# Two-layer gated cross-attention block: the second layer's values are multiplied by its output matrix ahead of the loop

## The chip, the cores and the metric

One core of one Trainium2 chip. The metric is device microseconds of one execution of the program. Engines: TensorE (PE, with its weight loads as PEld), VectorE (DVE), ScalarE (ACT), GpSimd (POOL) and SyncE (SP), which issues nearly all DMAs from one in-order queue.

## What is computed

Sixteen batches of 256 rows by 256 columns (x) pass two layers. Each layer has a cross-attention over 77 context rows and a feed-forward part, each added to x through a gate tanh(g). All values are f32.

```python
x = x + tanh(g_xattn[0]) * L0_xattn(layernorm(x), ctx, ctx, mask)     # 16 heads of 16
x = x + tanh(g_ffn[0])   * L0_ffn(layernorm(x))                       # fp4-quantised, hidden 704
x = x + tanh(g_xattn[1]) * L1_xattn(layernorm(x), ctx, ctx, lens)     # 16 heads of 64, rope
x = x + tanh(g_ffn[1])   * L1_ffn(layernorm(x))                       # butterflies, hidden 1024

def L1_xattn(query, key, value, lens):
    q, k, v = (layer_norm(query) @ Wq + bq), (layer_norm(key) @ Wk + bk), (layer_norm(value) @ Wv + bv)
    scores = rope(q) @ rope(k).T / 8, with -inf where the key's index >= lens[b]
    out = softmax(scores) @ v                                          # per head: 256x77 @ 77x64
    return concat_heads(out) @ Wo + bo                                 # 256x1024 @ 1024x256
```

The change rests on an identity: for each head h, softmax_h @ v_h @ Wo_h = softmax_h @ (v_h @ Wo_h), and v_h @ Wo_h depends on the batch's context alone.

## The kernel before

**Preparation.** It loads and transforms the weights (the fp4 quantisation of three matrices, the butterflies folded into two dense matrices) and projects keys and values of both layers for all batches at once (16 x 77 = 1232 context rows, ten tiles of 128). Keys and values go to DRAM scratch, from which the loop loads them a batch at a time. Pieces of it are written as words of a list: `v1_n` is the value projection of context tile n (n from 0 to 9), two units of 128x512 in the score banks Sc (a ring of four banks of psA), copied by ScalarE to a ring of three SBUF slots, stored by SP. `k1_n` is a quarter of a key group.

**The loop.** Each engine has its own written order of steps (ORDER_PE, ORDER_DVE, ORDER_ACT, ORDER_POOL, ORDER_SP at the end of the file). `b_s0:1` means step b_s0 of the batch one behind the newest. Steps named a_ belong to layer 0, b_ to layer 1. Three batches are in flight. BEGIN_PE and its fellows write out the preparation together with the first steps of batches 0 and 1. An engine executes its list strictly in order; between engines there are semaphores.

**Steps of one turn** that the text names: a_st, a_nm (statistics of x and its normalising; between them POOL's power for the reciprocal root), a_T (transposes), a_q (queries), a_s0 and a_s1 (scores of the two row halves), a_pt, a_o, a_y; a_fT, a_gu0 to a_gu3 (gate and up matrices, four quarters), a_hq, a_he, a_hr (fp4 quantisation of the hidden values on VectorE), a_hT, a_d; b_T, b_q0 to b_q3, b_s0, b_s1 (scores), b_m0 and b_m1 (the softmax's sum), POOL's b_n0 and b_n1 (its division), b_pt0 to b_pt7 (the probabilities' transposes, four heads each: 77 columns to a transpose, 32 in all), b_o0 to b_o3 (probabilities by values, one matmul a head, two heads in the two column halves), b_oT (ScalarE's copies of them), b_y0 and b_y1 (the output matrix, eight matmuls of 256 columns each), b_fT, b_e0 to b_e3, b_c0 and b_c1 (feed-forward; its residual ends the batch).

An f32 matmul appears as two MATMUL records, a transpose as one. psB has four banks A0, A1, B0, B1; a_T and a_q use A0 and A1, b_pt and b_y use B0 and B1, b_q, b_o and all scores the four banks of psA. DMAs of SP in a turn: a_k (kp), a_x (xa), b_k (kr, lrow), b_v (one load of v), a_v (twelve small loads of v0), b_y (the output store).

## Time and profile before

| | us |
|---|---|
| three runs, median (lowest to highest) | 1385.72 (1380.14 to 1388.91) |
| the profiled execution, its time | 1379.8 |
| its span, first to last instruction | 1377.7 |
| TensorE busy in the span | 1290.1 (94%) |
| VectorE busy | 1048.0 (76%) |
| ScalarE busy | 495.2 (36%) |
| POOL busy | 325.7 (24%) |
| DMA moved | 52.92 MB, mean 38 GB/s |

Busy time is the union of an engine's instructions. Matmuls are pipelined, so the mean duration of one is longer than its distance to the next; what one costs in a row of many is the group's busy time over its count. The DMA traffic lies almost wholly in the first 210 us.

### The profile page before, as it was taken

The numbers are of one execution on the slowest core, as the hardware profiler recorded it, in microseconds if no ns is written. First come the engines' busy times: TensorE is split into PE (matmuls) and PEld (weight loads), VectorE is DVE, ScalarE is ACT, GpSimd is POOL, SyncE is SP. The second block draws the span as 40 slices with busy tenths as digits, with TensorE's granted clock in tenths as the row PEclk, the third lists the DMA queues.
The fourth block names the chain that finished last, engine by engine and source line by source line (L and its number), as shares of the span: only waits on it lengthen the run. The fifth ranks groups of instructions, "written<-read, shape, count | busy, mean of one in ns | idle before, by whom it ended". The sixth has DMA issues, their size and how long they took to land.

```text
span 1377.7 us, 24032 instructions
## 1 busy us (share of the span) xinstructions
PE 1290.1 (94%) x8852; PEld 977.3 (71%) x8852; DVE 1048.0 (76%) x2022; ACT 495.2 (36%) x900; POOL 325.7 (24%) x297
## 2 busy tenths in 40 slices
...
GB/s 210 210 61 188 119 133 22 13 1 43 1 41 0 40 1 30 11 30 11 22 19 0 41 0 41 0 41 0 41 0 40 1 30 11 30 11 17 10 9 8
DMA packets 95571, 52.92 MB, mean 38 GB/s; under 512 B 66321, under 2 KB 90177, under 8 KB 95282
## 3 DMA queue, kind: packets, MB, share of 16 engines
...
## 4 chain that ended last, share of the span: by engine, by line
PE 76%; DVE 6%; DMA 5%; ACT 5%; issue 4%; SPq 2%; POOL 1%; DVEq 0%; ACTq 0%; POOLq 0%
PE psB L863 45%; PE psA L863 23%; PE psB L866 7%; ACT AR L649 3%; DMA xa<-in_x 2%; DVE sm L1514 1%; ACT AR L774 1%; DMA scr_v<-v 1%; PE psA L866 1%; DMA xb<-in_L_xattn_W_v 1%; DMA kp<-scr_k 1%; DMA scr_v<-xb 1%; DVE xb L1520 1%; DVE nm L1503 0%; POOL AR L614 0%
## 5 line engine op out<-in xcount | busy, mean ns | idle before, releaser
L614 POOL TENSOR_TENSOR AR<-AR,rl 128x1232 f32<-128x1232 f32 x64 | 143.3, 2248 | 611.1 <-DVE rl L1516 611.1
L649 ACT ACTIVATE AR<-psB 77x512 f32<-77x512 f32 (+2 forms) x256 | 134.9, 565 | 174.6 <-PE psB L866 137.9
L866 PE MATMUL psB<-ident,AR 128*77 128x128 f32 (+2 forms) x1024 | 149.6, 285 | 29.2 <-ACT AR L649 11.6
L866 PEld LDWEIGHTS psB<-ident,AR 128*77 128x77 f32 (+2 forms) x1024 | 112.5, 145 | 77.8 <-ACT AR L649 35.6
L863 PE MATMUL psB<-wo,AR 128*128 128x256 f32 x640 | 149.0, 384 | 1.8
L863 PEld LDWEIGHTS psB<-wo,AR 128*128 128x128 f32 x640 | 117.9, 190 | 22.7 <-ACT AR L649 5.1
L863 PE MATMUL psB<-AR,wexp 128*128 128x256 f32 x512 | 120.9, 386 | 0.7 <-ACT AR L649 0.7
L808 ACT ACTIVATE AR<-psB 128x352 f32<-128x352 f32 x64 | 29.6, 463 | 255.0 <-PE psB L863 255.0
L774 ACT ACTIVATE AR<-AR 128x1232 f32<-128x1232 f32 x64 | 78.8, 1230 | 115.2 <-DVE AR L1505 114.9
L863 PE MATMUL psB<-wcon,AR 128*128 128x256 f32 x512 | 117.3, 382 | 1.3 <-ACT AR L842 0.9
L863 PE MATMUL psA<-xT_b,wq 128*128 128x256 f32 x512 | 113.2, 379 | 0.0
L1503 DVE TENSOR_REDUCE nm<-psA 128x16 f32<-128x1232 f32 x64 | 91.1, 1423 | 24.7 <-PE psA L863 24.7
L1643 DVE SCALAR_TENSOR_TENSOR AR<-psA,bq,rope 128x256 f32<-128x256 f32 x256 | 104.7, 475 | 6.4 <-PE psA L863 5.6
L863 PEld LDWEIGHTS psB<-wcon,AR 128*128 128x128 f32 x512 | 95.9, 190 | 18.5 <-ACT AR L842 3.7
L863 PEld LDWEIGHTS psB<-AR,wexp 128*128 128x128 f32 x512 | 97.1, 194 | 15.8 <-ACT AR L649 1.1
L863 PEld LDWEIGHTS psA<-xT_b,wq 128*128 128x128 f32 x512 | 100.3, 196 | 10.3 <-issue 0.2
L1514 DVE TENSOR_REDUCE sm<-AR 128x16 f32<-128x1232 f32 x64 | 91.5, 1430 | 4.1 <-ACT AR L774 4.0
L863 PE MATMUL psB<-wd_T,AR 128*128 128x256 f32 (+1 forms) x384 | 94.3, 387 | 0.0
L1505 DVE TENSOR_TENSOR AR<-psA,nm 128x1232 f32<-128x1232 f32 x64 | 92.2, 1441 | 2.2
L863 PE MATMUL psB<-wg_T,xT_a 128*128 128x352 f32 x256 | 89.3, 472 | 1.4 <-DVE AR L1588 0.7
L863 PE MATMUL psB<-wu_T,xT_a 128*128 128x352 f32 x256 | 87.4, 464 | 0.0
L863 PEld LDWEIGHTS psB<-wd_T,AR 128*128 128x128 f32 (+1 forms) x384 | 70.2, 189 | 19.0 <-issue 10.6
...
## 6 DMA issues: line engine op xcount, KB each, us to landing
...
xa<-in_x SPq DMA_DIRECT2D x16, 256.0 KB, 3.0
out<-XB SPq DMA_DIRECT2D x16, 256.0 KB, 2.2
scr_v<-v SPq DMA_DIRECT2D x12, 256.0 KB, 3.4
kp<-scr_k SPq DMA_DIRECT2D x16, 154.0 KB, 2.9
scr_v<-xb SPq DMA_DIRECT2D x6, 256.0 KB, 2.9
```

What stands on the lines that cost most here:

```text
L614: nc.gpsimd.tensor_tensor(p_[t], p_[t], bc(rl[:, t, :].rearrange("p (r h) -> p r h", r=4), 3, K), ALU.mult).then_inc(s.pn, 1)
L649: nc.scalar.activation(dst, src, ACT.Copy).then_inc(s, 1)
L774: nc.scalar.activation(p_(t), p_(t), ACT.Exp).then_inc(s.p, 1)
L808: nc.scalar.activation(th[:, n % 2, :], A0[:, 0:HB], ACT.Tanh, scale=0.5).then_inc(a.th, 1)
L863: return nc.tensor.matmul(out_, lhsT, rhs, start=start, stop=stop, skip_group_check=True)
L866: return nc.tensor.transpose(out_, in_, ident[0:rows, 0:rows])
L1503: st.did(V.tensor_reduce(out=m4, axis=AX_X, op=ALU.max, negate=True, in_=scores4))
L1505: V.tensor_tensor(p_[t], scores4, bc(m4, 3, K), ALU.add).then_inc(s.sub, 1)
L1514: st.did(V.tensor_reduce(out=sm[:, t, :].rearrange("p (r h) -> p r h", r=4), in_=p_[t], axis=AX_X, op=ALU.add))
L1520: V.scalar_tensor_tensor(out=dst, in0=bank[:, 0:D], scalar=tg[:, gate:gate + 1], in1=src, op0=ALU.mult, op1=ALU.add).then_inc(done, 1)
L1643: last = V.scalar_tensor_tensor(out=rt[:, g % 2, f], in0=Sc[g][:, e * S:(e + 1) * S], scalar=bq1[:, g, e:e + 1], in1=rope[:, r, :], op0=AL ...
```

## The change

The values' projection is followed in the preparation by the product with wo1, for all batches and heads. `v1_n` has now 41 pieces: piece n projects the values of a head pair m for two context tiles, transposed (64 rows to a head), and multiplies those of the piece before by the head's 64 rows of wo1 (four matmuls of 64 rows by 256 columns, in two row halves). The result, 16 heads x 16 batches x 77 rows x 256 columns, goes to a scratch of 20.2 MB through a ring of four SBUF slots (vo_ring). ScalarE copies one unit of 128x256 and two of 128x512 a piece.

In the loop the probabilities of a row half are taken as one row of 1232 values, filled with zeros to 1280, and transposed in ten blocks of 128 (b_pt0 to b_pt5, two or four blocks each). b_y then sums ten matmuls of the blocks against vw, the batch's product rows in the same order. b_o and b_oT are gone. b_v loads vw in 25 DMAs of up to 128 rows of 1 KB, after the b_y1 of the batch before. a_T and a_q of batches from 2 on use the score banks Sc[0] and Sc[1]. a_gu reads its own copy xT_f. The written orders of all engines are new: in the loop a_gu3 stands ahead of b_c1 and a_gu2 ahead of b_c0, a_hT0 and a_d0 stand between the b_pt, and SP's list begins with a_x and a_v, then a_k. The quantisation of the three weight matrices is done in two halves each, k1_ring has two slots instead of three, and some small loads have semaphores of their own.

```diff
+NV = M1 * 5
+VT, VO = 3, 4
+FLAT = 1280
+V1_LOADS = 16 * 25
+PT1 = ((0, 4), (4, 8), (8, 10))
 ROW = 320
 NCH = 4 * ROW // P
 V_LOADS = 16 * 12
@@ -44,7 +49,7 @@
 RT = B * K - (NT - 1) * P
 KB = 4
 USES = {"kT": 5, "k0": 8, "v0": 5, "kN": 5, "bc": 8, "uT": 4, "g": 4, "dC": 4, "uA": 8, "uB": 8, "dB": 4, "dA": 4, "u": 4,
-        "uC": 6, "d": 3, **{f"v1_{n}": 2 for n in range(10)}}
+        "uC": 6, "d": 3, "v1_0": 1, **{f"v1_{n}": 3 for n in range(1, 40)}, "v1_40": 2}
...
-        ptB = area(12128, (H, S))[0:K]
-        pbf = area(16224, (T, H * K))
+        ptB = area(12128, (FLAT // P, S))
+        pbf = area(14688, (T, FLAT))
         gT = area(25344, (MF, S))
-        oT1 = area(18688, (M1, S))
+        vw = area(17248, (FLAT // P, D))
+        xT_b = area(19808, (C, S))
+        xT_f = area(5632, (C, S))
...
-        scr_v1 = nc.dram_tensor("scr_v1", (B, K, H1), F32, kind="Internal").ap()
+        scr_v1 = nc.dram_tensor("scr_v1", (H, B, K, D), F32, kind="Internal").ap()
...
+        def first_banks(i):
+            return (A0, A1) if isinstance(i, int) and i < 2 else (Sc[0], Sc[1])
+
+        def head_place(h):
+            return 4 * (h % 4) + h // 4
+
+        def values_out(r, units):
+            return sum(2 if u // 2 // M1 == 4 else 1 for u in range(units) if u % VO == r)
...
             def v1o(n):
                 def piece():
-                    flat = scr_v1.rearrange("b k d -> (b k) d")
-                    for h in range(2):
-                        u = 2 * n + h
-                        sp.wait_ge(pre_ev, E[f"v1_{n}"] + h + 1)
-                        sp.dma_start(flat[n * P:n * P + rows_of(n), 512 * h:512 * (h + 1)],
-                                     v1_ring[u % 3][0:rows_of(n), :]).then_inc(v1_done[u % 3], 16)
+                    k, m = (n - 1) // M1, (n - 1) % M1
+                    for e in range(2):
+                        u = 2 * (n - 1) + e
+                        sp.wait_ge(pre_ev, E[f"v1_{n}"] + (1 if n < NV else 0) + e + 1)
+                        flat = scr_v1[head_place(2 * m + e)].rearrange("b k d -> (b k) d")
+                        src = vo_ring[u % VO].rearrange("p (t n) -> p t n", t=2)
+                        if k < 4:
+                            sp.dma_start(flat[2 * k * P:(2 * k + 2) * P].rearrange("(t p) n -> p t n", p=P), src).then_inc(v1_done[u % VO], 16)
+                        else:
+                            sp.dma_start(flat[2 * k * P:(2 * k + 1) * P], src[:, 0, :]).then_inc(v1_done[u % VO], 16)
+                            sp.dma_start(flat[(2 * k + 1) * P:B * K], src[0:RT, 1, :]).then_inc(v1_done[u % VO], 16)
...
-                        sp.wait_ge(v1_done[r], 16 * ring_turns(20, r))
+                    for r in range(VO):
+                        sp.wait_ge(v1_done[r], 16 * values_out(r, 2 * NV))
+                    sp.wait_ge(pre_ev, E["end"])
+                    sp.wait_ge(k1_ps, 16)
                 else:
-                    sp.wait_ge(b.ot_ps, G * j)
-                sp.dma_start(v1[0:K, :, :].rearrange("k h n -> k (h n)"), scr_v1[j]).then_inc(b.v_in, 16)
+                    sp.wait_ge(b.y_ps, T * j)
+                for h in range(H):
+                    k = 0
+                    while k < K:
+                        m, p = (h * K + k) // P, (h * K + k) % P
+                        n = min(K - k, P - p)
+                        sp.dma_start(vw[p:p + n, m, :], scr_v1[h, j, k:k + n, :]).then_inc(b.v_in, 16)
+                        k += n
...
+                    at = E[f"v1_{n}"]
+                    if n < NV:
+                        w = rows_of(2 * (n // M1)) + rows_of(2 * (n // M1) + 1)
+                        if n == 2:
+                            for r in range(3):
+                                act.wait_ge(k0_done[r], 16 * ring_turns(8, r))
+                        copy(vt_ring[n % VT][:, 0:w], turn(at)[:, 0:w], pre_ev)
+                        at += 1
+                    if n:
+                        rows = rows_of(2 * ((n - 1) // M1) + 1)
+                        for e in range(2):
+                            u = 2 * (n - 1) + e
+                            bank = turn(at + e)
+                            if u >= VO:
+                                act.wait_ge(v1_done[u % VO], 16 * values_out(u % VO, u))
+                            if rows == P:
+                                copy(vo_ring[u % VO], bank[:, :], pre_ev)
+                            else:
+                                nc.scalar.activation(vo_ring[u % VO][:, 0:D], bank[:, 0:D], ACT.Copy)
+                                copy(vo_ring[u % VO][0:rows, D:2 * D], bank[0:rows, D:2 * D], pre_ev)
...
-                    rows = rows_of(n)
+                    at = E[f"v1_{n}"]
                     if n == 0:
                         pe.wait_ge(ld_kv1, 32)
-                        pe.wait_ge(pre_ev, E["kN"] + 5)
-                    for h in range(2):
-                        bank = turn(E[f"v1_{n}"] + h)
+                    if n < NV:
+                        k, m = n // M1, n % M1
+                        w = rows_of(2 * k) + rows_of(2 * k + 1)
+                        if m == 0:
+                            pe.wait_ge(pre_ev, E["kN"] + k + 1)
+                        bank = turn(at)
                         for c in range(C):
-                            last = mm(bank[0:rows, :], cT_n[:, c, n * P:n * P + rows], wv1[:, c, 512 * h:512 * (h + 1)], c == 0, c == C - 1)
+                            last = mm(bank[:, 0:w], wv1[:, c, m * P:(m + 1) * P], cT_n[:, c, 2 * k * P:2 * k * P + w], c == 0, c == C - 1)
                         last.then_inc(pre_ps, 1)
+                        at += 1
+                    if n:
+                        k, m = (n - 1) // M1, (n - 1) % M1
+                        if n == 1:
+                            pe.wait_ge(ld_wo1, 16)
+                        pe.wait_ge(pre_ev, E[f"v1_{n - 1}"] + 1)
+                        banks = turn(at), turn(at + 1)
+                        for i in range(2):
+                            rows = rows_of(2 * k + i)
+                            for e in range(2):
+                                last = mm(banks[e][0:rows, i * D:(i + 1) * D], vt_ring[(n - 1) % VT][64 * e:64 * e + 64, i * P:i * P + rows],
+                                          wo1[64 * e:64 * e + 64, m, :], True, True)
+                        last.then_inc(pre_ps, 2)
...
+                elif isinstance(i, int) and i == 1:
+                    pe.wait_ge(a.h, 4)
                 else:
-                    pe.wait_ge(a.h, 4 * i)
-                x_T(xn_a, A0).then_inc(a.T_ps, 1)
+                    pe.wait_ge(b.sub, T * i - T)
+                x_T(xn_a, first_banks(i)[0]).then_inc(a.T_ps, 1)
...
                         pe.wait_ge(a.x2, T * i + 1)
-                    elif not isinstance(i, int) or i < B - 1:
-                        pe.wait_ge(a.xT, i + 2)
-                        pe.wait_ge(a.qT, i + 2)
+                    else:
+                        pe.wait_ge(a.h, 4 * i + 4)
+                        if isinstance(i, int) and i == 0:
+                            pe.wait_ge(a.xT, 2)
+                            pe.wait_ge(a.qT, 2)
...
             def b_pt(n):
+                t, (m0, m1) = n // len(PT1), PT1[n % len(PT1)]
+
                 def piece(j):
                     if n == 0:
                         pe.wait_ge(b.y, T * j + T)
-                    pt_group(b, pbf, n % T, [QH * h + n // T for h in range(4)], n, B0, B1, j)
-                return piece
-
-            def b_o(g):
-                def piece(j):
-                    pe.wait_ge(b.pt, 8 * j + 2 * g + 2)
-                    if g == 0:
-                        pe.wait_ge(b.sub, T * j + T)
-                        pe.wait_ge(b.v_in, 16 * j + 16)
-                    for m in range(2):
-                        for e in range(2):
-                            h = 4 * g + 2 * m + e
-                            last = mm(Sc[g][64 * e:64 * e + 64, m * S:(m + 1) * S], v1[0:K, h, :], ptB[:, h, :], True, True)
-                    last.then_inc(b.ot_ps, 1)
+                    pe.wait_ge(b.pn, T * j + t + 1)
+                    if n >= 2:
+                        pe.wait_ge(b.pt, 6 * j + n - 1)
+                    for m in range(m0, m1):
+                        last = tr((B0, B1)[n % 2][:, (m - m0) * P:(m - m0 + 1) * P], pbf[:, t, m * P:(m + 1) * P])
+                    last.then_inc(b.pt_ps, 1)
                 return piece
 
             def b_y(t):
                 def piece(j):
-                    pe.wait_ge(b.pt, 8 * j + 8)
-                    for m in range(M1):
-                        if m % 2 == 0:
-                            pe.wait_ge(b.ot, G * j + m // 2 + 1)
-                        last = mm((B0, B1)[t][:, 0:D], oT1[:, m, t * P:(t + 1) * P], wo1[:, m, :], m == 0, m == M1 - 1)
+                    pe.wait_ge(b.pt, 6 * j + 5 + t)
+                    if t == 0:
+                        pe.wait_ge(b.v_in, V1_LOADS * j + V1_LOADS)
+                    for m in range(FLAT // P):
+                        rows = min(P, H * K - m * P)
+                        last = mm((B0, B1)[t][:, 0:D], ptB[0:rows, m, t * P:(t + 1) * P], vw[0:rows, m, :], m == 0, m == FLAT // P - 1)
...
-                    quant(pre, flat, flat, raw_e[:, 0:size], raw_y[:, 0:size], size // BLK, P, pre_q)
+                    size //= 2
+                    quant(pre, flat[:, 0:size], flat[:, 0:size], raw_e[:, 0:size], raw_y[:, 0:size], size // BLK, P, pre.sem)
+                    pre.n += 1
+                    pre.sync()
+                    quant(pre, flat[:, size:2 * size], flat[:, size:2 * size], raw_e[:, 0:size], raw_y[:, 0:size], size // BLK, P, pre_q)
...
 ORDER_PE = (
-    "b_o1:2 b_pt6:2 b_pt7:2 a_T:0 b_o2:2 a_q:0 b_o3:2 a_hT0:1 a_s0:0 b_y0:2 a_d0:1 a_s1:0 a_hT1:1 b_y1:2 a_d1:1 "
+    "b_pt1:2 a_hT0:1 b_pt2:2 a_d0:1 b_pt3:2 b_pt4:2 a_T:0 b_pt5:2 a_q:0 a_s0:0 b_y0:2 a_s1:0 a_hT1:1 b_y1:2 a_d1:1 "
     "a_pt0:0 a_pt1:0 a_o:0 b_fT:2 a_y0:0 a_y1:0 b_T:1 b_e0:2 b_q0:1 b_q1:1 b_q2:1 b_q3:1 a_fT:0 b_e1:2 a_gu0:0 "
-    "b_e2:2 b_e3:2 a_gu1:0 b_s0:1 b_c0:2 b_s1:1 a_gu2:0 b_c1:2 a_gu3:0 b_pt0:1 b_pt1:1 b_pt2:1 b_pt3:1 b_o0:1 "
-    "b_pt4:1 b_pt5:1 ")
+    "b_e2:2 a_gu1:0 b_e3:2 b_s0:1 a_gu2:0 b_c0:2 b_s1:1 a_gu3:0 b_c1:2 b_pt0:1 ")
...
 ORDER_DVE = (
-    "a_st:0 a_gu3:1 a_nm:0 a_hr0:1 a_hq1:1 a_he1:1 a_s0:0 a_hr1:1 a_d0:1 b_y0:2 a_s1:0 a_m0:0 b_y1:2 a_m1:0 a_d1:1 "
-    "b_fst:2 b_st:1 b_fnm:2 b_nm:1 a_y0:0 a_y1:0 a_fst:0 a_fnm:0 a_fe:0 a_fr:0 b_q0:1 b_q1:1 b_q2:1 a_gu0:0 b_q3:1 "
-    "a_gu1:0 b_s0:1 b_c0:2 b_m0:1 b_s1:1 a_gu2:0 b_m1:1 b_c1:2 a_hq0:0 a_he0:0 ")
+    "b_m1:2 a_st:0 a_nm:0 a_hq1:1 a_he1:1 a_hr1:1 a_s0:0 a_d0:1 b_y0:2 a_s1:0 a_m0:0 a_m1:0 b_y1:2 a_d1:1 b_fst:2 "
+    "b_st:1 b_fnm:2 b_nm:1 a_y0:0 a_y1:0 a_fst:0 a_fnm:0 a_fe:0 a_fr:0 b_q0:1 b_q1:1 b_q2:1 a_gu0:0 b_q3:1 a_gu1:0 "
+    "a_hq0:0 b_s0:1 a_gu2:0 a_he0:0 b_c0:2 b_m0:1 b_s1:1 a_hr0:0 b_c1:2 a_gu3:0 ")
...
 ORDER_SP = (
-    "a_k:0 a_x:0 b_k:1 b_v:1 a_v:0 b_y:2 ")
+    "a_x:0 a_v:0 a_k:0 b_v:1 b_k:1 b_y:2 ")
```

The other hunks (semaphores, ring places, ScalarE's copies that follow these steps, BEGIN lists, ORDER_ACT and ORDER_POOL) follow from these.

## Rows read from the trace of the kernel before

**Rows 1.** page, part 1: busy us of each engine (share of the span), instructions

```profile
PE 1290.1 (94%) x8852; PEld 977.3 (71%) x8852; DVE 1048.0 (76%) x2022; ACT 495.2 (36%) x900; POOL 325.7 (24%) x297
```

**Rows 2.** windows: busy us of PE, PEld, DVE, ACT, POOL; clock, DMA share, GB/s

```profile
0.00:209.60 209.60, 182.44 (x821) 123.15 (x821) 157.17 (x337) 75.30 (x150) 18.74 (x18) 0.96 0.59 152
282.00:355.00 73.00, 70.73 (x523) 54.53 (x521) 58.83 (x111) 27.46 (x50) 19.98 (x18) 1.00 0.09 21
```

**Rows 3.** instructions on tile XB: duration min/median/max, first and last start

```profile
L866 PE MATMUL psA<-ident,XB x64: 272/273/473, 209.6 to 1301.1; 128*128 128x128 f32 x64
```

**Rows 4.** groups by line and form, TensorE: busy us, mean ns, idle before

```profile
L863 PE MATMUL psB<-wo,AR 128*128 128x256 f32 x640 | 149.0, 384 | 1.8
...
L866 PE MATMUL psB<-ident,AR 128*77 128x128 f32 x512 | 73.0, 287 | 10.0 <-ACT AR L649 3.5 <-POOL AR L614 3.5 <-DVE XB L1520 2.9
L863 PE MATMUL psA<-AR,v 77*64 77x256 f32 x512 | 70.6, 399 | 0.0
```

**Rows 5.** groups by line and form, VectorE: busy us, mean ns, idle before

```profile
L1503 DVE TENSOR_REDUCE nm<-psA 128x16 f32<-128x1232 f32 x64 | 91.1, 1423 | 24.7 <-PE psA L863 24.7
...
L1326 DVE TENSOR_TENSOR AR<-AR 128x704 f32<-128x704 f32 x32 | 28.5, 892 | 1.1
```

**Rows 6.** timeline of one turn: start us, us, engine, line [idle before]

```profile
523.17 0.31 PE L863 MATMUL psA<-lrow,onesb 1*128 1x308 bf16 x4
...
536.82 1.35 PE L863 MATMUL psB<-wg_T,xT_a 128*128 128x352 f32 x4
...
537.12 0.48 DVE L1520 SCALAR_TENSOR_TENSOR XB<-psB,tg,XB 128x256 f32<-128x256 f32 x1
...
538.86 0.58 SPq L517 DMA_DIRECT2D kp<-scr_k  x1
...
539.18 1.04 PE L866 MATMUL psB<-ident,AR 128*77 128x128 f32 x8
...
539.62 0.47 SPq L509 DMA_DIRECT2D xa<-in_x  x1
...
542.54 0.75 DVE L1484 BATCH_NORM_STATS2 st_a<-xa 128x6 f32<-128x256 f32 x2 [0.41 <-DMA xa<-in_x]
...
545.79 0.65 PE L866 MATMUL psB<-ident,xn_a 128*128 128x128 f32 x4
...
547.39 2.00 PE L863 MATMUL psB<-xT_a,wq 128*128 128x256 f32 x8
...
549.42 0.60 ACT L768 ACTIVATE qT<-psB 128x512 f32<-128x512 f32 x1 [0.87 <-PE psB L863]
...
550.33 0.87 PE L866 MATMUL psB<-ident,AR 128*128 128x128 f32 x6
...
551.10 0.70 PE L863 MATMUL psA<-maskneg,identb 128*128 128x308 bf16 x4
...
551.24 5.99 SPq L536 DMA_DIRECT2D v<-scr_v  x12
...
556.02 2.95 PE L863 MATMUL psB<-wd_T,AR 128*128 128x256 f32 x12
...
568.08 1.09 PE L866 MATMUL psB<-ident,AR 128*128 128x128 f32 x8 [0.68 <-DVE xb L1520]
```

**Rows 7.** page, part 6, DMA issues: KB each, us to landing

```profile
scr_v<-v SPq DMA_DIRECT2D x12, 256.0 KB, 3.4
kp<-scr_k SPq DMA_DIRECT2D x16, 154.0 KB, 2.9
```

**Rows 8.** timeline of TensorE where b_o first runs

```profile
249.77 1.08 PE L863 MATMUL psA<-AR,v 77*64 77x256 f32 x8
...
250.79 0.66 PE L866 MATMUL psB<-ident,AR 128*77 128x128 f32 x4
```

**Rows 9.** windows of 5 us in the first turn after the preparation

```profile
220.00:225.00 5.00, 2.61 (x52) 2.64 (x56) 4.72 (x12) 0.00 (x0) 1.93 (x3) 0.61 0.00 0
...
240.00:245.00 5.00, 3.07 (x12) 1.64 (x10) 3.35 (x7) 2.17 (x3) 1.80 (x1) 1.00 0.00 0
```

More of the change, by code:

```diff
@@ L541, in b_k @@
                 if isinstance(j, int) and j == 0:
[L542 to L543 removed]
+                    for r in range(2):
+                        sp.wait_ge(k1_done[r], 16 * 8)
                     sp.wait_ge(len_out, 16)
@@ L800, in a_fT @@
                 act.wait_ge(a.fT_ps, i + 1)
-                copy(xT_a[:, :, :], A0[:, :].rearrange("p (c n) -> p c n", c=C), a.fT)
+                copy(xT_f[:, :, :], halves(A0), a.fT)
             def a_gu(n):
@@ L1285, in _ @@
                           **{f"b_q{g}": b_q(g) for g in range(G)}, **{f"b_s{t}": b_s(t) for t in both},
-                          **{f"b_pt{n}": b_pt(n) for n in range(8)}, **{f"b_o{g}": b_o(g) for g in range(G)},
+                          **{f"b_pt{n}": b_pt(n) for n in range(6)},
                           **{f"b_y{t}": b_y(t) for t in both},
@@ L1690 @@
 BEGIN_PE = (
[5 rows of a table removed]
[L1696 removed]
[4 rows of a table removed]
[L1701 removed]
[5 rows of a table removed]
[6 rows of a table added]
+BEGIN_ACT = (
[5 rows of a table added]
+BEGIN_DVE = (
[5 rows of a table added]
 BEGIN_POOL = (
[L1708 removed]
+    "a_st kv a_n0 a_n1 a_fst a_st@1 a_n0@1 a_n1@1 adds b_st a_fst@1 b_r0 b_r1")
 BEGIN_SP = (
[L1710 to L1712 removed]
[4 rows of a table added]
+    "row b_k")
 ORDER_PE = (
[1 row of a table removed]
[1 row of a table added]
     "a_pt0:0 a_pt1:0 a_o:0 b_fT:2 a_y0:0 a_y1:0 b_T:1 b_e0:2 b_q0:1 b_q1:1 b_q2:1 b_q3:1 a_fT:0 b_e1:2 a_gu0:0 "
[2 rows of a table removed]
[1 row of a table added]
 ORDER_DVE = (
[3 rows of a table removed]
[3 rows of a table added]
 ORDER_ACT = (
[L1724 to L1726 removed]
+    "b_s1:2 a_gu3:1 b_pt0:2 b_pt1:2 a_hT0:1 b_pt2:2 b_pt3:2 b_pt4:2 a_T:0 a_q:0 b_pt5:2 a_s0:0 a_hT1:1 a_s1:0 "
+    "a_pt0:0 a_pt1:0 a_oT:0 b_fT:2 b_T:1 a_fT:0 b_e0:2 b_e1:2 a_gu0:0 b_e2:2 a_gu1:0 b_e3:2 a_gu2:0 b_s0:1 ")
 ORDER_POOL = (
[L1728 removed]
+    "b_r2:2 b_r3:2 b_n0:2 b_n1:2 a_st:0 a_n0:0 a_n1:0 b_fst:2 b_st:1 a_fst:0 b_r0:1 b_r1:1 ")
 ORDER_SP = (
[L1730 removed]
+    "a_x:0 a_v:0 a_k:0 b_v:1 b_k:1 b_y:2 ")
 _INS = ["x", "ctx_1024", "_lenS2", "mask_1x1xSxS2_bk0", "g_xattn", "g_ffn",
```

109 lines of the change are left out of this document (43 added, 66 removed), and 34 rows, old and new, of tables (BEGIN_ACT, BEGIN_DVE, BEGIN_PE, BEGIN_SP).

## The prediction

> **What bounds the kernel now.** I read the page's busy times first, then the windows by stage, then the timeline of one turn of the loop. TensorE is busy 94% of the span [rows 1]. The windows show three stages [rows 2, 3]: a preparation up to the first b_T (the first transposes of XB, at 209.6 us; TensorE busy 182.4 of it), 15 turns from the first b_T to the last ((1301.1 - 209.6) / 15 = 72.8 us a turn), and a tail of 77 us. In a turn TensorE is busy 70.7 of 73 us and VectorE 58.8. So TensorE's queue sets the turn. The reader should see how little slack it has now, because this decides what removed work is worth: every chain through the other engines is at present covered by TensorE work, and some of the cover is what the change removes.
>
> **What it removes in a turn.** b_pt has 32 transposes, b_o 16 matmuls in two column halves, b_y 16 matmuls. By form they are busy 73.0, 70.6 us and, of the 640 records at 0.233 us on wo, b_y's 512 [rows 4]; per batch 4.6, 4.4 and 7.4 us, together 16.4. In their place come 20 transposes (20 x 0.143 = 2.9, or 2.6 at the rate of 8 in 1.04 us [rows 6]) and 20 matmuls of 256 columns (two records each, 40 x 0.233 = 9.3). TensorE does 11.9 to 12.2 us, 4.2 to 4.5 less; the waits of TensorE for ScalarE between the 32 transposes, 3.5 + 3.5 + 2.9 us over the run, are 0.6 a batch more. I take 4.65. Over 15 turns that would be 70 us. ScalarE loses six of twelve copies; it is far from a bound.
>
> **What of it reaches the end.** I lay the new written order over the measured turn, from b_s0 (523.17) to a_pt0 (568.08): 44.9 us [rows 6]. Outside this stretch the order of steps and their waits stay nearly as they are. It has three parts.
>
> (i) From b_s0 to the residual of b_c1 on VectorE (537.12): 13.95 us now. The new order has a_gu3 before b_c1, which is 2.4 us of TensorE more (536.82 to 539.18), so 16.2 to 16.3. VectorE's own list between the two agrees: two tops of two passes over 1232 columns (4 x 1.43), one total of one (1.4, and 0.25 for the reciprocal), a quantisation of 704 columns (four full passes of 0.89 and two of 0.53), a_gu (two of 0.52), a residual (0.48), 13.5 us, and some 0.3 between them, without a gap after b_s0's 2.1 [rows 5]. The small terms are from the same view. Both engines arrive together.
>
> (ii) From that residual to the next a_s0 (551.10): 13.98 us now. Here a chain runs that no reordering of TensorE shortens: the output store is issued, then xa is fetched behind it in SP's queue, lands (542.54), VectorE's statistics, POOL's power, VectorE's normalising, a_T (545.79), ScalarE's copy, a_q (547.39), ScalarE's qT (549.42, 0.60 long), a_s0 [rows 6]. a_x moves from second to first in SP's turn, 0.76 us earlier (539.62 against 538.86). So residual to a_T takes 8.67 - 0.76 = 7.9; a_T to a_q with nothing between but one b_pt 1.4 (the copy starts 0.7 behind a_T and takes 0.6); a_q to a_s0 2.03 + 0.60 + 0.07 = 2.7. Together 12.0. TensorE's own work in this part is now b_pt0 to b_pt5 (2.7 with changes of bank), a_hT0 0.8 (550.33 to 551.10), a_d0 2.9, a_T 0.45 and a_q 1.75 (both at the rates above), 8.6 at most [rows 6]: it stands idle about 3.5 us, where b_o0 to b_o3 and the longer b_pt used to stand. What waits behind the stall is a_s0, and VectorE's softmax behind that.
>
> (iii) From a_s0 to a_pt0: 16.98 us now; a_d0 leaves it (-2.88) and two b_y grow by two matmuls each (+4 x 0.44 = 1.74): 15.84.
>
> Sum 16.2 + 12.0 + 15.8 = 44.0 against 44.9: **0.9 us a turn, 13.5 over 15**, of the 4.65 taken off TensorE. The bounds: nothing at all, and 4.65.
>
> **A step that is moved on SP's queue.** a_k now stands behind a_v's twelve small loads, which take 5.99 us to issue [rows 6]. Issued near 548.2, and 2.9 us to landing [rows 7], kp arrives at 551.1, just when a_s0 (551.35 in the same count) wants it. I take 0; up to 1 us a turn is the bound. b_v grows from one load to 25 (V1_LOADS 16 x 25), some 12.5 us of SP and 1.26 MB; it starts at b_y1 and is wanted a turn later. Behind it stand only b_k, 20 us before its use, and b_y, which waits longer for another reason.
>
> **What the preparation gains in work.** TensorE forms the same values (80 matmuls of 256 columns for 40 of 512), and then 160 matmuls of 64 rows against wo1, four per piece, 40 pieces. No row has that shape. The nearest is b_o, four matmuls of 256 columns as two tiles with a full-array step before and after: 249.77 to 250.79, 1.02 us a group, 1.10 busy [rows 4, 8]. 40 x 1.02 to 1.10 = 41 to 44 us; I take 44. Below: eight records at wo's 0.233 halved, 0.93, so 37 us if both tiles overlap wholly; above: 1.86 a piece, 75 us, if they do not. Overlap by columns is what the row shows; these are row halves.
>
> The Trainium skill (TensorEngine Tiling, section on key properties) says that a change of tiling mode drains TensorE, and every piece here changes it twice. By its theoretical factor of two alone the added work would be 37 us, and the 80 changes of mode that come into the preparation speak against the change; that b_o's group takes 1.02 us and not 0.93 is in line with a small drain [rows 8].
>
> Is this work hidden? TensorE is busy 182.4 of the 209.6 us, and much of the other 27 is the first loading: nothing to hide 44 us in. ScalarE gains 120 copies less 20, some 50 us (units of 512 columns at 0.6) to its 75 [rows 2]: it fits. DMA writes 20.2 MB for 5.0: 80 units of 256 KB. A unit's slot is reused after a copy 0.6, an issue 0.45 and about 3.4 to landing [rows 7], 4.5 us, with four slots 1.1 us a unit, 90 us in all, within the 180 left after the layer norm of the context. It binds where pieces stand in a row (v1_5 to v1_12) or behind the long relayouts on SP; I take 0 for that beyond the idle time there is, up to 20. The quantisation in halves costs VectorE a microsecond or so, hidden (157 of 209.6 busy [rows 2]). b_T@0 then comes at 209.6 + 44 = 253.6.
>
> **Tail.** No a-step is left, b_pt to b_y stand alone for the last batch and save their 5 us.
>
> **Sum.** Span 1377.7 + 44 - 13.5 - 5 = 1403. The profiled execution's time is 2.1 above its span, and the median of the runs shown (1385.72) 5.9 above that execution; 1403 + 2 + 6 = 1411. That is 1.8% slower. A per cent, 14 us, is about what a measurement can tell from no change.
>
> **Rivals.** (a) *The chain does not bind*: residual to a_s0 is only TensorE's 8.6 us, and the turn falls by the full 4.65. For it: TensorE is busy 70.7 of 73 us, so little waits on anything but its own queue. Against: VectorE already waits for xa at 542.54, and all members of the chain are measured. 1411 - 15 x 3.75 = 1355. It decides from 2.6 us a turn on (15 x 2.6 = 39 = 44 - 5); faster by over a per cent needs 3.5. Chance 0.20. (b) *Half and half*: some of the stall goes, for instance by an earlier xa, and a turn gains 2 to 3 us: 1380 to 1395; chance 0.20. (c) *A dearer preparation*: the row halves do not overlap, or the outputs hold ScalarE's ring: up to +30, 1441; also a_k late by a microsecond, +15. Chance 0.14. (d) *The clock*: where TensorE first waited long for the rotated queries, busy 2.61 of 5 us, the granted clock was 0.61 in that window, the level of 1.2 GHz for most of it; where TensorE was busy 3.07 of 5 us in shorter pauses (240 to 245) it stayed 1.00 [rows 9]. My stalls are each below 1 us, so I take full clock; were it half for 5 us a turn, some 2.5 x 15 = 38 us more, 1450. Chance 0.06. The forecast itself, 1397 to 1425, has 0.40.
>
> **Chances.** Faster by over 1%: (a), 0.20. Within 1%: (b) and the forecast's lower edge, 0.22. Slower: 0.58. The range 1350 to 1440 takes in (a), (b), the forecast and most of (c).
>
> **What would show it.** The first transposes of XB near 254 us; 15 turns of 71.9 each (68 would prove (a)); TensorE busy near 66 of 72; a new wait of ScalarE's copies and of DVE xn_a in TensorE's list of waits, some 3.5 us a turn; the order of DMA issues out, xa, v, kp with kp no later than a_s0. A preparation under 240 or over 265 us, or a turn off by over a microsecond, makes it wrong.

## The result, and the profile after

The changed kernel takes 1413.18 us (median of 4 runs, 1410.84 to 1416.57); the kernel before, run beside it, 1385.07. The ratio is 1.0195, with a 95% interval of 1.0159 to 1.023: **1.95% slower**. 1411 was forecast. The profiled execution has a span of 1409.0 us against 1377.7, so 31.3 us are to be placed.

Part 1 of the page of the changed kernel, to be held against [rows 1]:

```profile
PE 1283.4 (91%) x8676; PEld 988.2 (70%) x8676; DVE 1038.9 (74%) x2054; ACT 487.6 (35%) x920; POOL 325.5 (23%) x297
```

TensorE is busy 6.7 us less in a span that is 31.3 us longer. The preparation doesn't hold almost all of the DMA traffic: before the change it moved 152 GB/s for 209.6 us [rows 2], 31.9 of the 52.92 MB. The span is divided at the first transposes of each b_T (tile XB in bank psA). The view of that tile, as in [rows 3]:

```profile
L909 PE MATMUL psA<-ident,XB x64: 272/273/473, 252.8 to 1338.0; 128*128 128x128 f32 x64
```

The windows by stage (busy us of PE, PEld, DVE, ACT, POOL; clock, DMA share, GB/s), as in [rows 2]. The first is the preparation, the second the first turn of the loop cut short, the third a later turn:

```profile
0.00:252.80 252.80, 227.64 (x1220) 161.84 (x1220) 161.78 (x368) 123.66 (x266) 17.82 (x18) 0.97 0.69 189
252.80:325.00 72.20, 57.66 (x364) 43.46 (x364) 55.42 (x95) 14.07 (x25) 15.84 (x14) 0.83 0.06 13
325.00:397.00 72.00, 66.99 (x484) 52.54 (x484) 57.38 (x111) 23.83 (x43) 19.37 (x19) 1.00 0.13 32
```

From the starts of b_T one after another (the first of its transposes each time) the two spans divide so:

| part | before | after | difference |
|---|---|---|---|
| start to b_T of batch 0 | 209.6 | 252.8 | +43.3 |
| first turn | 74.7 | 81.1 | +6.4 |
| the 13 turns behind it | 13 x 73.13 = 950.7 | 13 x 72.33 = 940.3 | -10.4 |
| last turn | 65.35 | 63.1 | -2.25 |
| from the last b_T to the end | 77.3 | 71.7 | -5.6 |
| span | 1377.7 | 1409.0 | +31.3 |

Each entry is rounded by itself, so the last column adds up to 31.3 within 0.2.

The preparation costs 43 us. The later turns give 12.6 of them back and the first turn takes 6.4 again. From b_T to b_T TensorE is busy 67.4 us in a full turn, 3.4 less than the 70.8 before, and yet the turn is only 0.8 shorter. Where this went is in the timeline of one turn, to be held against [rows 6]:

```profile
587.23 0.48 DVE L1576 SCALAR_TENSOR_TENSOR XB<-psB,tg,XB 128x256 f32<-128x256 f32 x1 [0.47 <-PE psB L906]
...
587.77 2.07 PE L909 MATMUL psB<-ident,AR 128*128 128x128 f32 x16 [0.69 <-DVE XB L1576]
...
588.98 0.38 SPq L535 DMA_DIRECT2D xa<-in_x  x1
...
590.63 3.05 PE L906 MATMUL psB<-wd_T,AR 128*128 128x256 f32 x12 [0.79 <-ACT AR L866]
591.83 0.75 DVE L1538 BATCH_NORM_STATS2 st_a<-xa 128x6 f32<-128x256 f32 x2 [1.42 <-DMA xa<-in_x]
...
593.61 1.09 PE L909 MATMUL psB<-ident,AR 128*128 128x128 f32 x8
...
594.95 0.65 PE L909 MATMUL psA<-ident,xn_a 128*128 128x128 f32 x4 [0.25 <-DVE xn_a L1547]
...
596.29 1.99 PE L906 MATMUL psA<-xT_a,wq 128*128 128x256 f32 x8 [0.47 <-ACT xT_a L684]
...
598.32 0.60 ACT L817 ACTIVATE qT<-psA 128x512 f32<-128x512 f32 x1 [2.08 <-PE psA L906]
...
599.16 0.69 PE L906 MATMUL psA<-maskneg,identb 128*128 128x308 bf16 x4 [0.88 <-ACT qT L817]
```

From b_c1's residual (587.23) to a_s0 (599.16) are 11.93 us. TensorE stands still five times in it: 0.69 for the residual, 0.79 for ScalarE's copy ahead of a_d0, 0.25 for the normalised x, 0.47 for the copy of its transpose, 0.88 for the rotated queries, 3.08 us together. A turn of 73 us before had 2.3 us without TensorE (73 - 70.73, [rows 2]); one of 72 us has 5.0 now.

### The profile page after: what moved, and what is told of

The parts are those of the page before. It is cut to its first block, busy times and chain, and to the rows that moved or that the text cites. A ratio compares the mean times of both kernels' runs of the same rounds, so it can differ in the third digit from the quotient of the medians.

```text
span 1409.0 us, 24825 instructions
## 1 busy us (share of the span) xinstructions
PE 1283.4 (91%) x8676; PEld 988.2 (70%) x8676; DVE 1038.9 (74%) x2054; ACT 487.6 (35%) x920; POOL 325.5 (23%) x297
## 4 chain that ended last, share of the span: by engine, by line
PE 51%; issue 25%; POOL 8%; DVE 6%; DMA 3%; ACT 3%; SPq 2%; POOLq 0%; DVEq 0%; ACTq 0%
PE psB L906 29%; PE psA L906 17%; PE psB L909 3%; POOL AR L649 3%; POOL AR L656 2%; PE psA L909 2%; POOL AR L655 1%; ACT AR L684 1%; POOL XB L640 1%; DVE ve_b L1685 1%; DMA scr_v<-AR 1%; DMA scr_row<-AR 1%; DMA AR<-in_ctx 1%; DMA scr_v<-vo 1%; ACT xT_a L684 1%
## 5 line engine op out<-in xcount | busy, mean ns | idle before, releaser
L684 ACT ACTIVATE AR<-psB 128x512 f32<-128x512 f32 (+1 forms) x240 | 122.4, 539 | 374.5 <-PE psB L909 340.5
L906 PE MATMUL psB<-AR 128*128 128x256 f32 (+2 forms) x768 | 186.8, 397 | 0.4 <-DVE AR L1444 0.3
L906 PEld LDWEIGHTS psB<-AR 128*128 128x128 f32 (+1 forms) x768 | 145.7, 195 | 31.3 <-issue 9.0
L909 PE MATMUL psB<-ident,AR 128*128 128x128 f32 x832 | 123.1, 287 | 35.9 <-DVE XB L1576 10.3
L909 PEld LDWEIGHTS psB<-ident,AR 128*128 128x128 f32 x832 | 91.0, 142 | 71.2 <-ACT AR L684 19.4
L906 PE MATMUL psA<-AR,wq 128*128 128x256 f32 x512 | 113.1, 379 | 0.0
L906 PE MATMUL psB<-wd_T,AR 128*128 128x256 f32 (+1 forms) x384 | 98.7, 400 | 11.6 <-ACT AR L866 11.6
L906 PEld LDWEIGHTS psA<-AR,wq 128*128 128x128 f32 x512 | 100.6, 196 | 10.0
L906 PE MATMUL psB<-wg_T,AR 128*128 128x352 f32 x256 | 92.6, 485 | 4.6 <-DVE AR L1644 3.9
L906 PE MATMUL psB<-wu_T,AR 128*128 128x352 f32 x256 | 86.9, 462 | 0.0
L655 POOL TENSOR_TENSOR AR<-AR 128x256 f32<-128x256 f32 x64 | 46.6, 728 | 151.7 <-DVE AR L1699 151.5
```

The source lines that it names most:

```text
L655: nc.gpsimd.tensor_tensor(q1[:, g, 0, :], rt[:, g % 2, 0], rt[:, g % 2, 1], ALU.add)
L684: nc.scalar.activation(dst, src, ACT.Copy).then_inc(s, 1)
L906: return nc.tensor.matmul(out_, lhsT, rhs, start=start, stop=stop, skip_group_check=True)
L909: return nc.tensor.transpose(out_, in_, ident[0:rows, 0:rows])
```

## The experiments

Two theories are at issue for the loop. **A, the chain**: from b_c1's residual to a_s0 the path is store, xa, statistics, power, normalising, a_T, a_q; take it away and some 3 us a turn come free. **B, the hand-offs**: TensorE's own list in this part, with a wait for a copy of ScalarE behind nearly every step, is as long as the chain; take the chain away and next to nothing comes free. For the preparation the question is whether the two row halves of the second product overlap, and whether its 44 us are TensorE's.

All experiments start from the changed kernel, but e9, which starts from e3. e2 and e3 contain e1. A turn is the spacing of the b_T in the middle of the loop.

**e1: fetch x before the output store.**

```
-    "a_x:0 a_v:0 a_k:0 b_v:1 b_k:1 b_y:2 ")
+    "a_x:0 b_y:3 a_v:0 a_k:0 b_v:1 b_k:1 ")
```

The last turn that is written out (last = 3 in `schedule`) becomes one more than the largest offset.

> The kernel after, with one edit: SP issues the load of xa ahead of the output store of the batch before, so that it no longer waits for b_c1's residual. Theory A (the chain from that residual through xa, a_st, a_nm and a_T holds TensorE in the stretch before a_s0): VectorE's 1.4 us of waiting for xa in a turn goes, POOL's division of b_n1 becomes the next member, a_T comes 1 us or more earlier, the turn falls from 72.3 to 71.3 or less, 15 us in all. Theory B (what holds TensorE there are its own hand-offs, each a step that waits for ScalarE's copy of the step before: b_pt0, a_d0, a_q, a_s0): only the 0.25 us for which a_T itself waited can go, 4 us in all, inside the measurement.

Measured: 1409.88 us, ratio to the kernel before 1.0162 (1.0124 to 1.02); the turn 72.03 instead of 72.33, as theory B said. xa is no longer behind the store, and the 0.25 in front of a_T is gone, but what TensorE waits for around it stays. The timeline of TensorE in e1:

```profile
591.43 2.08 PE L909 MATMUL psB<-ident,AR 128*128 128x128 f32 x16 [0.69 <-DVE XB L1576]
594.29 3.05 PE L906 MATMUL psB<-wd_T,AR 128*128 128x256 f32 x12 [0.79 <-ACT AR L866]
...
598.31 0.65 PE L909 MATMUL psA<-ident,xn_a 128*128 128x128 f32 x4
...
599.65 1.99 PE L906 MATMUL psA<-xT_a,wq 128*128 128x256 f32 x8 [0.47 <-ACT xT_a L684]
602.52 0.69 PE L906 MATMUL psA<-maskneg,identb 128*128 128x308 bf16 x4 [0.88 <-ACT qT L817]
```

**e2: x's statistics and normalising a stage ahead as well.** a_st goes to behind b_q3 and a_nm to behind a_gu1 in VectorE's order (and a_st on POOL with it), so that the normalised x lies ready long before a_T.

```
-    "b_m1:2 a_st:0 a_nm:0 a_hq1:1 ... b_q3:1 a_gu1:0 "
+    "b_m1:3 a_hq1:2 ... b_q3:2 a_st:0 a_gu1:1 a_nm:0 "
```

> As the run before, and VectorE's a_st and a_nm and POOL's power stand a stage earlier, in the idle time ahead of a_gu1, so that a_T finds its input long ready. TensorE's order is untouched. Theory A: the whole chain is off the path, the turn falls towards 69 to 70 us (35 to 45 us in all). Theory B: the waits before b_pt0, a_d0, a_q and a_s0 (0.7, 0.8, 0.5, 0.9) all stay, only a_T's 0.25 goes; 72.0 a turn.

Measured: 1415.74 us, ratio 1.0223 (1.0181 to 1.0266); the turn 71.98. The chain is off the path: the normalising that feeds a_T runs at 574.15, over 20 us before its use at 597.63.

```profile
574.15 0.74 DVE L1547 TENSOR_SCALAR xn_a<-xa,mv_a,ra_a 128x256 f32<-128x256 f32 x2
...
590.86 2.08 PE L909 MATMUL psB<-ident,AR 128*128 128x128 f32 x16 [0.69 <-DVE XB L1576]
...
601.89 0.69 PE L906 MATMUL psA<-maskneg,identb 128*128 128x308 bf16 x4 [0.88 <-ACT qT L817]
```

The turn gained 0.35 us in all. The span is 1.4 us longer than that of the changed kernel all the same: 13 turns gave 4.5, and the first turn (84.5) took 3.5, the start 1.0 and the tail 1.4. Theory A as the price of the stall falls, and B stands: with the chain gone, the hand-offs hold TensorE for all but 0.3 us as long. The load of kp doesn't hold it in their place: issued at 597.80 and 2.8 us to landing (the median of this run), it is there near 600.6, 1.0 us before the rotated queries are done (601.65).

**e3: the same, and the transposes and queries of x first.** If B is right, the remedy is to put TensorE work between a step and the copy that its successor waits for.

```
-    "b_pt1:2 a_hT0:1 b_pt2:2 a_d0:1 b_pt3:2 b_pt4:2 a_T:0 b_pt5:2 a_q:0 a_s0:0 b_y0:2 ... b_pt0:1 ")
+    "a_T:0 b_pt0:2 b_pt1:2 a_hT0:1 a_q:0 b_pt2:2 a_d0:1 b_pt3:2 b_pt4:2 a_s0:0 b_pt5:2 b_y0:2 ... ")
```

ScalarE's order follows, and SP issues a_k ahead of a_v.

> As the run before, and TensorE's and ScalarE's orders are rewritten in the stretch: a_T right behind b_c1, b_pt0 and b_pt1, a_hT0, a_q, b_pt2, a_d0, b_pt3 and b_pt4, a_s0, b_pt5. Each step that needs a copy of ScalarE now has other work in front. kp is loaded ahead of v. Both theories: all four waits go, some 2.8 us, and a_T's; turn 69.2 to 69.8, 40 us in all over 15 turns: 1370, faster than both kernels. If it stays above 71 us a turn, VectorE is the bound and neither holds.

Measured: **1366.5 us**, ratio 0.985 (0.9811 to 0.9889), so this version is 1.5% faster than the kernel before and 3.3% faster than the changed one; the turn 68.58, 3.75 less than the changed kernel's and 0.6 under the expectation. A window of one turn of e3, then the groups of three steps' matmuls, first in the changed kernel and then in e3 (busy us, mean ns, idle before and its releaser):

```profile
560.00:628.58 68.58, 66.35 (x485) 52.66 (x484) 58.68 (x112) 24.07 (x44) 20.02 (x19) 1.00 0.13 34
```

```profile
L906 PE MATMUL psB<-wd_T,AR 128*128 128x256 f32 (+1 forms) x384 | 98.7, 400 | 11.6 <-ACT AR L866 11.6
...
L906 PE MATMUL psA<-xT_a,wq 128*128 128x256 f32 x112 | 27.9, 392 | 6.4 <-ACT xT_a L684 6.4
...
L906 PE MATMUL psA<-maskneg,identb 128*128 128x308 bf16 x128 | 22.5, 297 | 14.5 <-ACT qT L817 11.3 <-DMA kp<-scr_k 1.5 <-DVE AR L1561 0.8
```

```profile
L906 PE MATMUL psB<-wd_T,AR 128*128 128x256 f32 (+1 forms) x384 | 94.6, 388 | 0.8 <-ACT AR L866 0.8
...
L906 PE MATMUL psA<-xT_a,wq 128*128 128x256 f32 x112 | 27.6, 391 | 0.0
...
L906 PE MATMUL psA<-maskneg,identb 128*128 128x308 bf16 x128 | 22.5, 298 | 1.7 <-DVE AR L1561 0.8 <-ACT AR L684 0.7 <-ACT wcon L684 0.2
```

Three waits, 32.5 us over the run in the changed kernel, have shrunk to 2.5. From b_T to b_T TensorE stands still 2.2 us instead of 5.0, which is 2.7 of the 3.75, and it is busy 66.35 us instead of 67.38 with the same matmuls, which is the other 1.0. Part of it stands in the groups above, in the matmuls of wd_T (98.7 to 94.6 us over the run). A reading of this, not tested: a row of matmuls that ends in front of a wait counts its last ones in full, and one that is followed at once by other work does not.

**e8: e3's order of TensorE, without the statistics ahead.** It tells whether the place of a_T alone made e3 fast. As in e3, a_k is ahead of a_v.

```
ORDER_PE, ORDER_ACT: as in e3;  ORDER_DVE, ORDER_POOL: as in the changed kernel
-    "a_x:0 a_v:0 a_k:0 b_v:1 b_k:1 b_y:2 ")
+    "a_x:0 a_k:0 a_v:0 b_v:1 b_k:1 b_y:2 ")
```

> The orders of TensorE and ScalarE of e3 (a_T ahead of b_pt0, a_q behind a_hT0, a_d0 between the transposes), but the statistics of x (a_st, a_nm) back in the same turn's place, as in the changed kernel; SP has a_x, a_k, a_v, b_v, b_k, b_y. It tells whether the place of a_T alone made e3 fast, or the place together with the statistics a stage ahead. Theory 'both together': the chain from VectorE's residual of b_c1 over xa, statistics, power and normalising to a_T takes 7.7 us in the changed kernel and has nothing of TensorE beside it now; in e3 a_T stood 0.5 us before that residual, so a_T comes 8.1 us later than in e3, of which 0.3 was another wait: a turn of 76.5 us, 4 more than the changed kernel's 72.3, up to 80 if the pause of 8 us brings the clock down; time 1470 to 1530. Theory 'the place alone': the turn stays at e3's 68.6 and the time near 1367.

Measured: 1495.36 us, ratio 1.0823 (1.0763 to 1.0883); the turn 78.5. TensorE's wait and its windows of 5 us in e8:

```profile
613.74 1.11 PE L909 MATMUL psA<-ident,xn_a 128*128 128x128 f32 x4 [7.68 <-DVE xn_a L1547]
```

```profile
605.00:610.00 5.00, 1.06 (x5) 0.58 (x4) 3.85 (x6) 0.00 (x0) 0.54 (x1) 0.84 0.31 98
610.00:615.00 5.00, 1.26 (x6) 1.26 (x7) 3.38 (x12) 0.11 (x1) 2.41 (x2) 0.50 0.28 49
615.00:620.00 5.00, 5.00 (x24) 4.58 (x23) 4.76 (x8) 2.60 (x6) 0.00 (x0) 0.63 0.05 5
```

Of the 9.9 us above e3's turn, 7.5 are standing still (9.7 against 2.2 us a turn), nearly all of it the chain, now with nothing of TensorE beside it. The rest, 2.4, is the clock: it was at half from 608.4 to 618.6, and for the last 4.9 us of this, from a_T at 613.74 on, TensorE was busy throughout (4.9 x 0.5). The four kernels make a square (turn in us):

| | statistics in their place | statistics a stage ahead |
|---|---|---|
| a_T late | 72.33 | 71.98 |
| a_T first | 78.5 | 68.58 |

Either edit alone is worth 0.3 or costs 6.2; both together are worth 3.7. That is what two paths of nearly equal length look like. (The turns of the right column have x fetched ahead of the store as well, which by e1 is worth 0.3 by itself, and the lower row has a_k ahead of a_v.)

**e4: six of the twenty transposes left out.**

```
-                    for m in range(m0, m1):
+                    for m in range(m0, m0 + 1 if n in (3, 4) else m1):
```

> The kernel after without six of a batch's twenty transposes of probabilities (three each of b_pt3 and b_pt4, so that parts of ptB hold old data). They lie between a_d0 and a_T, 0.64 us of TensorE. Theory A: a_T waits for its input anyway, nothing changes (72.3 a turn). Theory B or plain bound by TensorE's work: 0.4 to 0.64 us less a turn until a_T's own input binds: 71.9.

Measured: 1419.66 us in one run; the usual turn 72.2, three of the turns 73.7 to 73.9. Next to nothing was won by less work: a_T simply waits longer for the normalised x (10.3 us over the run instead of 1.7). This is what theory A says. Read with e2 it is no contradiction: in the changed kernel the chain is the longer of the two paths, but only by some 0.3 us. The row of e4 and one of its windows:

```profile
L909 PE MATMUL psA<-ident,xn_a 128*128 128x128 f32 x56 | 9.1, 284 | 10.3 <-DVE xn_a L1547 10.3
```

```profile
817.70:821.10 3.40, 3.40 (x8) 2.49 (x8) 3.21 (x6) 0.00 (x0) 0.00 (x0) 0.50 0.24 49
```

The three longer turns are the clock's. In each the granted clock was at half for 3.4 us, here from 817.7 on, with TensorE busy; ahead of it stood four waits of 0.69, 0.79, 0.79 and 0.47 us between 808 and 818, none of them over 1 us.

**e5: two of ten matmuls of each half of b_y left out.**

```
-                    for m in range(FLAT // P):
+                    for m in range(FLAT // P - 2):
```

> The kernel after without two of the ten matmuls in b_y0 and in b_y1 (the last two blocks of keys are left out), 4 x 0.44 = 1.75 us of TensorE a turn in the stretch from a_s0 to a_pt0. If that stretch is set by TensorE's work alone, as the prediction has it, the whole 1.75 us a turn is gained, 26 us in all. If VectorE's softmax and quantisation set it, nothing.

Measured: 1385.96 us in one run, with 1389.74 for the kernel before beside it; the turn 70.64, 1.69 less. Four matmuls at 0.42 us come off the turn whole. So the stretch behind a_s0 is TensorE's own, and the one ahead of it is not. The same kind of edit is worth 0.1 us in one and its full price in the other.

**e7: both halves of the second product on rows 0 to 63.**

```
-  ... vt_ring[(n - 1) % VT][64 * e:64 * e + 64, i * P:i * P + rows],
+  ... vt_ring[(n - 1) % VT][0:64, i * P:i * P + rows],
-  ... wo1[64 * e:64 * e + 64, m, :], True, True)
+  ... wo1[0:64, m, :], True, True)
```

> The kernel after with both heads of a pair computed from rows 0 to 63 (the second head's values are then the first's), so that the four matmuls of a piece all want the same half of the array. If the two row halves overlap in the kernel after, as 1.06 us a piece says, these take 1.9 a piece: 40 x 0.8 = 32 us more, first b_T near 285. If they don't overlap, nothing changes.

Measured: 1440.96 us in one run; the first b_T at 282.05, 29.2 later than in the changed kernel. Its timeline of TensorE, and behind it that of the changed kernel:

```profile
62.88 1.99 PE L906 MATMUL psA<-wo,vt 64*128 64x256 f32 x8
64.80 1.99 PE L906 MATMUL psB<-xT_a,wq 128*128 128x256 f32 x8
```

```profile
65.93 1.13 PE L906 MATMUL psA<-wo,AR 64*128 64x256 f32 x8
66.99 1.13 PE L906 MATMUL psA<-AR 128*128 128x256 f32 x4
68.05 1.13 PE L906 MATMUL psA<-wo,vt 64*128 64x256 f32 x8
```

Eight records take 1.06 us from start to start on two row halves and 1.92 on one. The halves do overlap, and the preparation pays for TensorE's time when they do not: 40 x 0.86 = 34.4 us of work, 29.2 of them in the first b_T; up to there TensorE stood still 3.4 us less than in the changed kernel and lost 1.7 us less to the clock.

**e6: the second product 16 columns wide instead of 256.**

```
-  ... mm(banks[e][0:rows, i * D:(i + 1) * D], ... wo1[64 * e:64 * e + 64, m, :], True, True)
+  ... mm(banks[e][0:rows, i * D:i * D + 16], ... wo1[64 * e:64 * e + 64, m, 0:16], True, True)
```

> The kernel after with the preparation's second product cut to 16 of 256 columns in each of its 160 matmuls; copies, stores, waits and order stay. If the 43 us by which the preparation grew are TensorE's work, the first b_T comes 25 to 34 us earlier (from 252.8 to about 220 to 228; fixed parts and mode changes stay). If ScalarE's copies or the 20 MB of stores set it, b_T stays within 5 us of 252.8.

Measured: 1408.71 us in one run; the first b_T at 250.38, only 2.5 us earlier than in the changed kernel (starts of the same preparation differ by some us, as is said below, but not by 20). The expectation missed by over 20 us. The timeline of TensorE in e6, and the windows of 20 us of e6 and then of the changed kernel, show where the removed work went:

```profile
68.10 0.62 PE L906 MATMUL psA<-wo,vt 64*128 64x16 f32 x8
68.66 2.35 PE L906 MATMUL psB<-AR 128*128 128x308 f32 x8
...
75.41 0.62 PE L906 MATMUL psA<-wo,vt 64*128 64x16 f32 x8 [3.55 <-ACT AR L684]
76.06 2.03 PE L906 MATMUL psA<-AR 128*128 128x256 f32 x4
```

```profile
40.00:60.00 20.00, 19.34 (x48) 10.81 (x48) 5.87 (x10) 9.10 (x19) 0.00 (x0) 0.66 0.69 241
60.00:80.00 20.00, 16.43 (x93) 12.26 (x93) 19.04 (x75) 8.75 (x20) 0.00 (x0) 0.90 1.00 204
80.00:100.00 20.00, 20.00 (x77) 13.98 (x76) 2.76 (x7) 9.00 (x19) 0.00 (x0) 0.50 0.60 200
```

```profile
40.00:60.00 20.00, 19.18 (x54) 11.06 (x54) 6.33 (x12) 8.97 (x20) 0.00 (x0) 0.74 0.78 269
60.00:80.00 20.00, 19.07 (x103) 13.09 (x105) 19.65 (x78) 10.60 (x24) 0.00 (x0) 1.00 0.98 203
80.00:100.00 20.00, 20.00 (x106) 14.53 (x103) 9.58 (x20) 12.90 (x29) 0.00 (x0) 1.00 0.64 215
```

A piece takes 0.55 us from start to start instead of 1.06, so 40 x 0.5 = 20 us of work left TensorE, and not the 25 to 34 expected. It still hands its outputs to ScalarE and the stores in full, and with less work per piece TensorE meets that limit: it waits 3.55 us for a copy at 75 and 5.4 for a free slot of the ring near 140, and stands still 4.7 us more in all between 20 and 160. Behind the first wait it runs at half clock for 24 us: the group at 76.06 takes 1.96 us from start to start and the same group of the changed kernel (66.99) 1.06. The time lost to a granted clock under 1 in these 140 us, window by window, is 23 us in e6 and 7 in the changed kernel, 16 more; 2.5 of them lie ahead of the first wait and have nothing to do with the edit. 13.6 for the clock, 4.7 of idle time and the 2.5 that were won make 21, against the 20 removed. That is an account in one run, not a separate test. It says that the narrow product would have paid nearly its full price and that the wait on the outputs, with the clock behind it, gave it back. So TensorE's work and the outputs are near each other here too, and less of the one alone wins little.

**e9: another end of VectorE's beginning, on e3.**

```
-    "... b_s0 a_gu0@1 b_s1 a_gu1@1 a_hq0@1 a_he0@1 a_gu2@1 b_m0 a_hr0@1 a_gu3@1")
+    "... b_s0 a_gu0@1 b_s1 a_st@2 a_gu1@1 a_nm@2 a_gu2@1 b_m0 a_gu3@1 a_hq0@1 a_he0@1 a_hr0@1")
```

> e3 with the written beginning of VectorE changed at its end: a_st@2 and a_nm@2 among the first a_gu and ahead of the softmax's second half, a_gu3@1 ahead of the quantisation a_hq0@1 and a_he0@1, and SP fetches x of batch 2 ahead of b_k. In e3 TensorE waited 6.83 us in its first turn for POOL's product of probabilities (behind the power of a_st), and 1.66 and 2.22 us for VectorE's a_gu in front of the first and second wg product. Theory: all three waits go or shrink to a third, so the first turn of 79.7 falls by 7 to 10 us to 70 to 73 and the time from 1366.5 to about 1358. Rival: the first turn is held by other work of VectorE that is only shifted (the late a_hr0, then a_hT0): the first turn stays within 3 us of 79.7 and the time within 1363 to 1369.

Measured: 1365.47 us, ratio 0.9868 (0.9817 to 0.992); the first turn 80.2, against 79.7 in e3. Of the 6.83 us for POOL 1.55 are left, but a wait of another kind stands in their place. TensorE in e9:

```profile
303.03 1.54 PE L909 MATMUL psB<-ident,AR 128*128 128x128 f32 x6 [5.13 <-DVE AR L1378]
```

What is moved forward in VectorE's list comes out late elsewhere in it. The forecast of e9's rival came true, for the turn and the time; that VectorE's work alone sets the first turn is read from these waits, not tested.

## Why the prediction came out as it did, step by step

**The turn: 0.9 predicted, 0.8 measured, and its three parts.** From b_s0 to a_pt0 44.0 us were laid out and 43.97 measured (571.01 to 614.98). Part (i) 16.2, measured 16.22; part (ii) 12.0, measured 11.93, of which residual to a_T 7.9 and 7.72, a_T to a_q 1.4 and 1.34, a_q to a_s0 2.7 and 2.87; part (iii) 15.8, measured 15.82. The rest of the turn grew by 0.1. Laying a new written order over a measured turn, with the measured links of the chain, gave the price of a steady turn.

**What held TensorE in part (ii).** The path through xa was sized rightly, and it does bind (e4). What failed is the margin. The prediction set the path of 12.0 us against 8.6 of TensorE's bare work and so called it one "that no reordering of TensorE shortens", with 3.5 us of idle time in it. The term left out was the wait at each hand-off. Of the 3.08 us of waits the trace puts 0.69 on the residual and 0.79 on the copy ahead of a_d0; neither is on the path, and the prediction had them at nothing. The 0.47 ahead of a_q and the 0.88 ahead of a_s0 are on the predicted path, which runs through these two copies, and only 0.25 us are left that a_T waits for x. With its hand-offs TensorE's list is 11.6 us long (e2: residual 0.54 ahead of the transposes at 590.86, a_s0 at 601.89; the same edges in e1 give 11.6 too), 0.3 under the path, and e2, with the part of the path ahead of a_T gone, gains 0.35. Rival (a), "the chain does not bind", with the turn falling by the full 4.65, rested on the same sum of bare work and was out of reach even without the chain. Only the two edits of e3 together gave nearly that: 68.58 against 73.13, 4.55 us.

**The work taken off.** 4.65 us a turn held 0.6 for waits for ScalarE between the transposes. Of the 9.9 us that it added up for them, the row [rows 4] names ScalarE for 3.5 only; the rest is GpSimd and VectorE. TensorE's busy time fell by 3.4 us a turn in the changed kernel and by 4.4 in e3 (70.8 to 66.35), where its rows of matmuls are less broken up.

**kp.** It was said to arrive just when a_s0 wants it. TensorE's first load of a_s0 is put down to kp (1.25 us), its matmul to qT (0.88), and once in the run kp is the last releaser of a matmul, for 1.5 us. That is a tie within a microsecond, as said.

**The preparation: +44 predicted, +43.3 measured.** The group of b_o [rows 8] was the right price for a shape that the trace did not have: 1.02 to 1.10 a piece against 1.06. Eight kernels with this preparation (the changed one and all experiments but e6 and e7) had their first b_T between 252.8 and 263.0 us, so the agreement to a microsecond is partly luck. The mean granted clock of their first 130 us ran from 0.92 to 0.96, up to 5 us, and e3, the latest, had 5.6 us more without TensorE in them; it waited 7.8 us for the load of the down weights, the changed kernel 1.0. Why one start differs from the next stays open. The Trainium skill (TensorEngine Tiling, key properties) says that changing the tiling mode drains TensorE. The 0.13 us above the 0.93 of eight halved records are in line with a small drain, but no run here sets it apart. The Trainium skill (TensorEngine Tiling, theoretical speedup) gives a factor of up to two where a dimension is 64 or less. The measured factor is 1.92 / 1.06 = 1.8. That the outputs may hold ScalarE's ring beyond the idle time was taken at 0 with a bound of 20: the changed kernel shows 3.0 us on it, and e6 shows how near the limit is.

**The first turn: missed.** The prediction priced all 15 turns alike. The first cost 81.1 us against 74.7 before, +6.4. TensorE's waits in it:

```profile
282.91 1.45 PE L906 MATMUL psB<-wg_T,AR 128*128 128x352 f32 x4 [1.66 <-DVE AR L1644]
...
287.76 1.45 PE L906 MATMUL psB<-wg_T,AR 128*128 128x352 f32 x4 [2.22 <-DVE AR L1644]
...
292.33 1.17 PE L909 MATMUL psB<-ident,AR 128*128 128x128 f32 x8 [1.93 <-POOL AR L649]
...
294.99 1.94 PE L909 MATMUL psB<-ident,AR 128*128 128x128 f32 x8 [1.49 <-DVE AR L1644]
```

VectorE and GpSimd have no slack here, and b_o's matmuls, which ran in this place before, no longer cover them; that is read from the waits, not tested. From the one first turn to the other TensorE's idle time went from 10.3 to 16.0 us, +5.7. The mean granted clock fell from 0.91 to 0.85, which is 6.8 and 12.0 us of lost time, +5.1. The work taken off is 4.4. Together 6.4. Rival (d) of the prediction, the clock after the stalls, came true for this one turn and for no other of the changed kernel, whose clock stayed at 1.00 in all steady turns. Its reason, that stalls under 1 us leave the clock alone, is weaker than it looked: in e4 three turns with such stalls ran 3.4 us at half clock.

**The tail and the sum.** Tail -5.6 for -5. In the prediction's counting the 15 turns from the first b_T to the last were to lose 13.5 us and lost 6.3 (1090.8 to 1084.5): 10.4 and 2.25 gained, 6.4 given back in the first turn. The span came out at 1409.0 for 1403, and the 6 us are that turn. The time is 1413 and not 1417 because the profiled execution of the changed kernel lies 2.3 below its median, not 5.9. These two misses, +6 and -4, have nothing to do with each other, so 1413 for 1411 is closer than the account behind it; that is luck.
